# Expert logits of a fused attention and mixture-of-experts kernel: VectorE product and sum in place of a TensorE transpose and matmul, with the choice and the ranks one batch later

**Profiler page.** One profiled execution on the slowest core, in us unless ns is written; L12 is line 12 of the kernel. 1 busy time (PEld: TensorE's weight loads), 2 busy tenths in 40 slices (PEclk: granted clock), 3 DMA queues, 4 the chain that ended last, 5 costly groups with the idle time before them and its releaser, 6 DMA issues.

```text
span 888.0 us, 38737 instructions
## 1 busy us (share of the span) xinstructions
PE 838.4 (94%) x14337; PEld 558.4 (63%) x14338; DVE 534.7 (60%) x1669; ACT 610.1 (69%) x642; POOL 279.3 (31%) x492
## 2 busy tenths in 40 slices
PE   4999999999999999999999999999999999974995
PEld 3556666666666666666666666666666666644995
DVE  6446666666666666666666666666666666534543
ACT  1767777777777777777777777777777777751653
POOL 3222233332233323223333223332322333212543
PEclk8999999999999999999999999999999999985998
DMA  7546666665566665566666566666556666784772
GB/s 171 118 122 149 134 152 143 152 144 134 135 150 150 142 138 134 138 138 152 143 152 142 135 135 150 147 146 138 134 137 141 151 142 150 191 201 129 217 229 88
DMA packets 146029, 130.78 MB, mean 147 GB/s; under 512 B 67072, under 2 KB 131659, under 8 KB 145994
## 3 DMA queue, kind: packets, MB, share of 16 engines
q1 hardware_dynamic: 141330, 124.71, 59.9%
q0 software_dynamic: 3136, 5.08, 2.2%
q10 hardware_dynamic: 1528, 0.56, 0.3%
HBM read 41.24 MB, written 8.68 MB: 56 GB/s over the span
## 4 chain that ended last, share of the span: by engine, by line
PE 73%; DVE 12%; issue 8%; DMA 3%; SPq 2%; DVEq 1%; ACT 1%; POOL 0%; ACTq 0%; POOLq 0%
PE ps L1207 22%; PE ps L1168 16%; PE ps L1098 10%; PE ps L1117 8%; PE ps L1356 3%; PE ps L1370 3%; DVE arena L689 3%; PE ps L1131 2%; DMA arena<-arena 2%; PE ps L1124 2%; PE ps L1109 1%; DVE arena L696 1%; DVE arena L710 1%; SPq L456 1%; DVE y_stats L773 1%
## 5 line engine op out<-in xcount | busy, mean ns | idle before, releaser
L567 ACT ACTIVATE arena<-ps 128x1200 f32<-128x1200 f32 x512 | 571.8, 1169 | 214.0 <-PE ps L1168 213.9
L1207 PE MATMUL ps<-arena 128*17 128x200 f32 x6144 | 312.0, 336 | 0.0
L1207 PEld LDWEIGHTS ps<-arena 128*17 128x17 f32 x6144 | 154.5, 97 | 143.9 <-issue 79.5
L1168 PE MATMUL ps<-arena 64*128 64x100 bf16 x6144 | 194.0, 206 | 7.0 <-DMA arena<-arena 5.5
L1168 PEld LDWEIGHTS ps<-arena 64*128 64x128 bf16 x6144 | 154.9, 94 | 54.4 <-issue 25.7
L313 POOL TENSOR_TENSOR arena<-arena 128x512 bf16<-128x512 f32 (+1 forms) x96 | 108.5, 1130 | 111.3 <-DVE arena L696 111.2
L680 DVE CAST arena<-ps 128x512 bf16<-128x512 f32 (+1 forms) x96 | 63.3, 659 | 88.1 <-PE ps L1098 86.5
L1117 PE MATMUL ps<-wv_s,arena 128*128 128x128 f32 (+1 forms) x768 | 116.2, 291 | 0.0
L1098 PE MATMUL ps<-arena,wk_s 128*128 128x512 f32 (+1 forms) x192 | 105.6, 633 | 5.3 <-DMA arena<-in_ctxT 5.3
L710 DVE COPY arena<-ps 128x512 f32<-128x512 f32 (+1 forms) x96 | 62.1, 647 | 66.6 <-PE ps L1117 59.5
L1117 PEld LDWEIGHTS ps<-wv_s,arena 128*128 128x128 f32 (+1 forms) x768 | 92.0, 187 | 11.9 <-issue 0.3
(11 more groups left out here) (115 smaller groups left out, 628.3 us busy)
## 6 DMA issues: line engine op xcount, KB each, us to landing
arena<-arena SPq DMA_DIRECT2D x192, 192.0 KB, 3.7
arena<-arena SPq DMA_DIRECT2D x192, 169.0 KB
arena<-in_ctxT SPq DMA_DIRECT2D x64, 256.0 KB, 3.5
arena<-arena SPq DMA_DIRECT2D x380, 25.0 KB, 1.9
arena<-in_pack SPq DMA_DIRECT2D x32, 259.0 KB, 3.2
arena<-in_ctxT SPq DMA_DIRECT2D x32, 210.0 KB, 2.5
arena<-y_dram SPq DMA_DIRECT2D x32, 128.5 KB, 3.0
y_dram<-pad_s SPq DMA_DIRECT2D x8, 385.5 KB
```

The costliest lines, as they stand in the source:

```text
L567: nc.scalar.activation(probs[u % PSLOTS], ps[:, r:r + UB, 0:4 * N], ACT.Exp, scale=SCALE)\
L1168: return nc.tensor.matmul(ps[:, bank, c * N:(c + 1) * N], ks[t // HT][rows, j, t % HT * P:(t % HT + 1) * P], qs[t // HT][rows, j, :], star ...
L1207: last = nc.tensor.matmul(ps[q:q + VW, O_BANK, c:c + 2 * N], va[:, t, p, :], probs[u % PSLOTS][:, k, i * 2 * N:(i + 1) * 2 * N], start=(t ...
```

**Starting point.**

| what | value |
|---|---|
| TensorE matmul busy | 838.4 us (94%) |
| VectorE busy | 534.7 us (60%) |
| ScalarE busy | 610.1 us (69%) |
| GpSimd busy | 279.3 us (31%) |
| TensorE matmul busy from 300 to 500 us | 197.91 of 200 us, granted clock 1.00 |
| R0's transpose starts in two neighbouring batches | 450.11 and 474.04 us: 23.93 us for a batch |
| VectorE is through with both variances behind V0 | 450.22 us |
| scores behind R0 / matmul of K2 starts | 450.41 for 0.67 us / 451.07 us |
| VectorE ends the copy behind OX / starts the one of V2 | 465.10 / 466.60 us |
| VectorE has emptied V2, credit written | 467.59 us |
| matmul of O ends / VectorE adds its result (L757) | 468.11 / 468.26 for 0.29 us |
| matmul of K1 starts | 468.77 us |
| VectorE addition of 128 values in SBUF (L650) | 0.29 us |

**Computes.**

```python
x = x + attention(layernorm(x), ctx)        # 16 heads of 8, softmax over 1444, wo, bo
y = layernorm(x)                            # 3200 rows of 128
logits = y @ centroids.T                    # 8 experts
assign = argmax(logits, axis=-1)            # first of the largest
onehot = one_hot(assign, 8)
# each row goes through its own expert:
z = layernorm(y) * ln_g[e] + ln_b[e]
out = x + y + relu(z @ W1[e] + b1[e]) @ W2[e] + b2[e]
```

**Modification.** VectorE multiplies the normalized rows by all eight centroids (100 x 8 x 128 values, the centroids now laid out over 100 partitions) and sums each 128 to the logits. R0 and R1 leave TensorE, and VectorE's copy `take_yT` leaves with them. The product is made in batch b where the copy was; the sum is made in batch b+1 between OX and V2, and the choice of the expert between V2 and O. R2 moves from slot 15 to slot 9 of batch b+1, and VectorE takes it right behind the product of the next rows; the row store moves one batch later as well. The first and the last batches get orders of their own.

```diff
-JOBS = ["K0", "OT", "OX", "V2", "O", "K1", "V0", "R0", "K2", "V1", "R1", "Q", "R2"]
+JOBS = ["K0", "OT", "OX", "V2", "O", "K1", "V0", "R2", "K2", "V1", "Q"]
-SLOT = {..., "V0": 8, "R0": 9, "K2": 10, "V1": 12, "R1": 13, "Q": 14, "R2": 15}
+SLOT = {..., "V0": 8, "R2": 9, "K2": 10, "V1": 12, "Q": 14, "R3": 0, "R4": 15}
...
-        cent_s = sb("cent_s", [D, E])
+        cent_s = sb("cent_s", [N, E, D])
...
-            def take_yT(n):
-                dve.wait_ge(aux_ps, n + 1)
-                nc.vector.tensor_copy(yT[:, :], ps[:, AUX_BANK, 0:N]).then_inc(aux_free, 1)
+            def centroid_products(link):
+                link.count(nc.vector.tensor_tensor(y_cent[:, :, :], y_s[:, :].unsqueeze(1).to_broadcast([N, E, D]),
+                                                   cent_s[:, :, :], ALU.mult))
+            def add_products(link):
+                link.meet()
+                link(nc.vector.tensor_reduce(logit[:, :], y_cent[:, :, :], AX.X, ALU.add))
...
             def batch(b, par, kind, ahead=True):
...
                     take_both(job(b, "OX", kind))
...
+                if placed:
+                    add_products(clink)
                 take_values(b, 2, job(b, "V2", kind))
+                if placed:
+                    choose(clink)
                 if previous:
                     rlink = residual(b - 1, b - 1, job(b, "O", kind))
...
                 if previous:
-                    take_yT(job(b, "R0", kind))
+                    centroid_products(rlink)
+                if placed:
+                    slink = place_rows(b - 2, job(b, "R2", kind))
+                    pick_rows(par, slink)
                 if keys:
                     split_keys(b + 1, other, 2, job(b, "K2", kind))
...
-                if previous:
-                    choose(b - 1, rlink, job(b, "R1", kind))
                 if queries:
                     split_queries(b + 2, par, job(b, "Q", kind))
-                if previous:
-                    place_rows(rlink, job(b, "R2", kind))
                 copy_out(b)
-                if previous:
-                    pick_rows(other, rlink)
```

More of the change, by code:

```diff
@@ L74 @@
 O_BANK, AUX_BANK = 6, 7
-JOBS = ["K0", "OT", "OX", "V2", "O", "K1", "V0", "R0", "K2", "V1", "R1", "Q", "R2"]
-SLOT = {"K0": 0, "OT": 2, "OX": 3, "T": 3, "V2": 4, "O": 5, "K1": 6, "V0": 8, "R0": 9, "K2": 10, "V1": 12, "R1": 13,
-        "Q": 14, "R2": 15}
+JOBS = ["K0", "OT", "OX", "V2", "O", "K1", "V0", "R2", "K2", "V1", "Q"]
+SLOT = {"K0": 0, "OT": 2, "OX": 3, "T": 3, "V2": 4, "O": 5, "K1": 6, "V0": 8, "R2": 9, "K2": 10, "V1": 12, "Q": 14,
+        "R3": 0, "R4": 15}
 EARLY_BANK = {"K0": 0, "K1": 1, "K2": 2, "V0": 3, "V1": 4}
@@ L88 @@
     "first": ["K0", "T", "V2", "K1", "V0", "K2", "V1", "Q"],
+    "second": [n for n in JOBS if n != "R2"],
     "middle": JOBS,
     "late": [n for n in JOBS if n != "Q"],
-    "last": [n for n in JOBS if n[0] in "OR" or n == "V2"],
-    "after": ["OT", "OX", "O", "R0", "R1", "R2"],
-    "again": ["T", "Q", "O", "R0", "R1", "R2"],
+    "last": ["R3", "OT", "OX", "V2", "O", "R4"],
+    "after": ["OT", "OX", "O", "R2"],
+    "again": ["T", "Q", "O", "R2"],
 }
 FIRST_JOB, BASE = {}, 0
-for _kind, _batches in (("before", 1), ("first", 1), ("middle", B - 3), ("late", 1), ("last", 1),
+for _kind, _batches in (("before", 1), ("first", 1), ("second", 1), ("middle", B - 4), ("late", 1), ("last", 1),
                         ("after", 1), ("again", B)):
@@ L104, in job @@
     if kind == "middle":
-        return (b - 1) * len(JOBS) + at
+        return (b - 2) * len(JOBS) + at
     if kind == "again":
@@ L124, with build @@
 ARENA = 22116
-def build(nc, x, ctxT, wqT, wkT, wvT, woT, bo, centT, pack, w2, b2, ident, rank, headmask, lower, ids, first_row,
+def build(nc, x, ctxT, wqT, wkT, wvT, woT, bo, cent, pack, w2, b2, ident, rank, headmask, lower, ids, first_row,
           prefix, tile_row, pad_row, out):
@@ L163, in build @@
         y_stats, y_mv, y_var, y_rstd = (sb(n, [N, w]) for n, w in (("y_stats", 6), ("y_mv", 2), ("y_var", 1), ("y_rstd", 1)))
-        x1_s, y_s, yT = sb("x1_s", [N, D]), sb("y_s", [N, D]), sb("yT", [D, N])
+        x1_s, y_s = sb("x1_s", [N, D]), sb("y_s", [N, D])
+        y_cent, logit = sb("y_cent", [N, E, D]), sb("logit", [N, E])
         lmax, lfirst, slot_f = (sb(n, [N, 1]) for n in ("lmax", "lfirst", "slot_f"))
@@ L233, in build @@
                   ("wq", wq_s[:, :], wqT), ("wv", wv_s[:, :], wvT), ("bo", bo_s[:, :], bo),
-                  ("wo", wo_s[:, :], woT), ("cent", cent_s[:, :], centT), ("lower", lower_s[:, :, :], lower),
+                  ("wo", wo_s[:, :], woT), ("cent", cent_s[:, :, :], cent), ("lower", lower_s[:, :, :], lower),
                   ("rank", rank_s[:, :], rank), ("run", run[:, :], first_row),
@@ L259, in build @@
         o_copied, o_steps = sems("o_copied o_steps")
-        r_chain, r_var_in, r_std, r_norm, r_hot, r_slot, r_id, p_chain, rp_chain = sems(
-            "r_chain r_var_in r_std r_norm r_hot r_slot r_id p_chain rp_chain")
+        r_chain, slot_chain, r_var_in, r_std, r_norm, r_hot, r_slot, r_id, p_chain, rp_chain = sems(
+            "r_chain slot_chain r_var_in r_std r_norm r_hot r_slot r_id p_chain rp_chain")
         y_var_in, y_std, yp_chain, z_done, r_row = sems("y_var_in y_std yp_chain z_done r_row")
@@ L275, in build, with __init__, count @@
         f_T_ps, f_T, f_h_ps, f_hid, f_y_ps, f_half, f_o_done = sems("f_T_ps f_T f_h_ps f_hid f_y_ps f_half f_o_done")
-        X_STEPS, R_STEPS, Q_STEPS, O_STEPS = 2, 8, 2, 3
+        X_STEPS, R_STEPS, Q_STEPS, O_STEPS, S_STEPS = 2, 8, 2, 3, 3
         block = stack.enter_context(nc.Block())
         class Chain:
-            def __init__(self, eng, s, i, per):
-                self.eng, self.s, self.i, self.per, self.n = eng, s, i, per, 0
-            def __call__(self, ins):
+            def __init__(self, eng, s, i, per, done=0):
+                self.eng, self.s, self.i, self.per, self.n = eng, s, i, per, done
+            def count(self, ins):
                 self.n += 1
@@ L289, in __call__, with meet @@
                 ins.then_inc(self.s, 1)
+            def meet(self):
                 self.eng.wait_ge(self.s, self.i * self.per + self.n)
+            def __call__(self, ins):
+                self.count(ins)
+                self.meet()
         @block.gpsimd
@@ L358, in store_rows, with batch @@
                                              rows[par][:, :], None).then_inc(row_stored[par], 16)
-            def batch(b, other, rows_before, ahead):
+            def batch(b, other, rows_before, ahead, stores=True):
                 last_part(b + 1, other, 0)
@@ L371, in batch @@
                 last_part(b + 1, other, 2)
-                if rows_before is not None:
-                    store_rows(b - 1, b - 1, other)
+                if stores:
+                    store_rows(b - 2, b - 2, 1 - other)
             query_norm(0)
@@ L379, in _ @@
             query_norm(2)
-            batch(0, 1, None, True)
+            batch(0, 1, None, True, False)
             for name in ("ids", "pad"):
@@ L386, in _ @@
                                     pad_s[k * P // 2:(k + 1) * P // 2, :]).then_inc(row_stored[k], 16)
-            with pool.Fori(0, B // 2 - 2) as i:
-                batch(i * 2 + 1, 0, i, True)
+            batch(1, 0, 0, True, False)
+            with pool.Fori(0, B // 2 - 3) as i:
                 batch(i * 2 + 2, 1, i, True)
+                batch(i * 2 + 3, 0, i + 1, True)
+            batch(B - 4, 1, B // 2 - 3, True)
             batch(B - 3, 0, B // 2 - 2, False)
@@ L393, in _ @@
             check_sums(B - 2)
+            store_rows(B - 3, B - 3, 1)
             row_norm(B - 2)
@@ L501, in _ @@
             batch(0, 1, "first")
+            batch(1, 0, "second")
             with sp.Fori(0, B // 2 - 3) as i:
-                batch(i * 2 + 1, 0, "middle")
                 batch(i * 2 + 2, 1, "middle")
-            batch(B - 5, 0, "middle")
+                batch(i * 2 + 3, 0, "middle")
             batch(B - 4, 1, "middle", False)
@@ L783, in y_norm, with choose @@
                                         ALU.subtract, ALU.mult).then_inc(r_row, 1)
-            def take_yT(n):
-                dve.wait_ge(aux_ps, n + 1)
-                nc.vector.tensor_copy(yT[:, :], ps[:, AUX_BANK, 0:N]).then_inc(aux_free, 1)
[L789 to L795, removed]
+            def centroid_products(link):
[4 more added lines that the diff above has]
+                link(nc.vector.tensor_reduce(logit[:, :], y_cent[:, :, :], AX.X, ALU.add))
+            def choose(link):
+                link(nc.vector.tensor_reduce(lmax[:, :], logit[:, :], AX.X, ALU.max))
+                link(nc.vector.tensor_scalar(leq[:, :], logit[:, :], lmax[:, :], None, ALU.is_equal))
                 link(nc.vector.tensor_tensor(lrank[:, :], leq[:, :], rank_s[:, :], ALU.mult))
@@ L798, in choose, with place_rows @@
```

(68 more changed lines are left out.)

**After the run.** The edit cost 2.3% of the run time.

The kernel takes 909.68 us (median of four runs, 907.34 to 910.34) against 888.88 us of the kernel before (886.91 to 889.63): a ratio of 1.0233, 95% interval 1.0219 to 1.0247, or 20.8 us more. The profiled execution is the fastest of the four, at 907.34 us.

A forecast was written before the change was run, and what follows sets the result against it. TensorE, busy 197.91 of 200 us, was taken to bound the middle. -0.17 + 0.6 + 0.3, about 0.7 us a batch, makes 20 us over 29 batches; with 1.5 us at the end 910 us, taken as 908, range 892 to 918.

The forecast's parts named there:

- The jobs taken off TensorE: TensorE, each batch: R0 and R1 leave, 0.57 us less; R2 costs its 0.45 us in full at slot 9.
- R2's old slot: Slot 15, which R2 leaves: scores there already wait for ScalarE's exponentials, so only 0.05 us a batch is won.
- K2's wait: Shared bank: VectorE's product, estimated at 1.2 us, runs before R2 is taken, so K2 starts 0.6 us later a batch.
- K1's wait: Shared bank: the 1.1 us choice precedes the addition of O, so K1 starts 0.3 us later a batch.
- The sum is free: VectorE ahead of V2: the sum of the products, 1.2 us, fits into a gap of 1.5 us.
- The whole: All per-batch terms: -0.17 + 0.6 + 0.3, about 0.7 us more a batch, 20 us over 29 batches.
- The end: End of the kernel: product and sum in one chain replace transpose, copy and matmul, adding about 1.5 us.
- The other side: Neither bank wait appears, slot 15 gives back R2's time, 0.57 us a batch won, about 873 us; chance of faster 0.10.

**Why the prediction was right: the jobs left TensorE, and the bank's waits took their place.**

The time was forecast at 908 us, within 892 to 918, and 909.68 us was measured. Direction, size and main mechanism held; most of the terms were off, and that the time came out this close is in part luck, as the paragraph on the whole shows.

**The main cause.** TensorE is nearly full before (197.91 of 200 us). Between the units of attention it does its side jobs, each in a slot of its own, and all of them pass through one PSUM bank in a fixed order: a job waits until VectorE has read the one before it. The change put VectorE's new work in front of two readings of that bank, those of R2 and O (the output of attention), so that the key jobs behind them, K2 and K1, started 0.36 and 0.23 us later in each batch. It also moved R2, the products that count the rows, from a slot where they were free to one where they are paid. With the 1.19 us product put behind the reading of R2 the kernel took 896.45 us; with the choice of the expert put behind the reading of O it took 902.78 us; with both, 892.35 us, so the two orders are worth 17.3 of the 20.8 us. With R2 also back in its old slot 15 it took 873.19 us, 15.6 us less than before the change. These kernels have the same instructions as the changed one, but for their semaphores.

**The jobs taken off TensorE.** 0.57 us a batch were counted for the transpose of the rows and the matmul of their logits, and 0.45 us for R2, which comes into the transpose's slot. Start to start, slot 13 lost 0.28 us with the logits, as counted (0.27). In slot 9 the transpose held TensorE 0.23 us up to the scores and R2 holds it 0.45 us; with the waits ahead of them, the way from the weighted sums to the scores went from 1.65 to 1.91 us. That is 0.26 us more, where 0.15 were counted: the transpose was worth 0.23 us and not 0.30, and R2 started 0.13 us behind the credit of the bank (457.72 to 457.85), the transpose 0.06 us behind it. Why R2 starts later isn't shown.

**R2's old slot gives nothing back.** Slot 15, which R2 left, was to win 0.05 us a batch; none came. Without R2 the way from the last weighted sums to the scores fell from 1.59 to 1.15 us, and from those scores to K0 it rose from 0.74 to 1.19 us: together 2.33 us before and 2.34 after. The second half of these scores starts 0.05 us behind the end of an exponential of 1.17 us. With both orders mended, putting R2 back into slot 15 saved 19.2 us, and the way from the weighted sums to K0 was 2.33 us again.

**K2's wait.** The key job K2 was to wait 0.6 us a batch, since VectorE makes its product before it reads R2. 0.36 us were measured (1.03 us from the scores to K2, 0.67 before), and with the product behind the reading the 0.36 us were gone. The product took 1.19 us, as estimated from the rows (1.2). What was mis-sized is how VectorE's instructions follow each other: the product began 0.08 us before the variance ahead of it ended (457.81 against 457.89), and the reading of R2 began 1.11 us after the product's start, not 1.2. R2 itself also began 0.07 us later than counted, as said above. So K2 started 1.48 us after R2 began (457.85 to 459.33), where 1.7 us were counted. The page "VectorE: DVE Perf Modes" of the Trainium skill (section "The TRN2 errata") gives (N + 151) / 0.96 ns for an fp32 `tensor_tensor` addition. By it I estimate 1224 ns for 1024 values; the product of this trace took 1191 ns, 3% less, and 1216 ns in the median of the run that has it behind the reading of R2.

**K1's wait.** The key job K1 was to wait 0.3 us a batch, since VectorE chooses the expert before it reads O. 0.23 us were measured (0.89 us from the scores to K1, 0.66 before). The choice took 1.09 us (451.03 to 452.12), as before.

**The sum is free.** VectorE's sum of the products was said to fit into its gap ahead of V2, the values' last job. It took 1.21 us, and VectorE still waited 0.49 us behind it.

**The whole.** 0.7 us a batch over 29 batches was forecast, 20 us: 0.9 us of waits less 0.17 us of TensorE's own work. The slots read above give 0.36 and 0.23 us of waits and next to nothing for TensorE's own work (0.26 us more in slot 9, 0.28 less in slot 13, none in slot 15), so waits that were forecast too long stand against savings that did not come. The mean over 25 batches rose by 0.58 us (24.06 to 24.63). A single batch showed 0.75 us (24.68 us, from K1 to K1, against the 23.93 us that were read before), but the mean batch of before is longer than the one that was read.

The end was forecast to cost 1.5 us. Of the 3.1 us behind the last of the 25 batches, 0.6 us fall ahead of the last addition of O (82.0 us before, 82.6 after), and 2.5 us behind it. In the chain there, product and sum take 2.42 us up to the choice (814.75 to 817.17), where copy and logits took 0.76 us (799.79 to 800.55): 1.7 us of it. The rest of it, about 0.8 us, was not traced to an instruction.

The profiled executions differ by 17.5 us and the medians by 20.8; the profiled one after is the fastest of its four. The traces account for the 17.5 us; that the median came within 2 us of the forecast is in part luck.

**The other side.** The way to a faster kernel was that neither wait appears and slot 15 gives back R2's time, so that 0.57 us a batch are won, with about 873 us. Once the orders were mended neither wait appeared, but slot 15 gave nothing back: that kernel took 892.35 us. 873.19 us were reached by leaving R2 where it was, and that this is the same number is chance. That kernel's mean batch is 0.76 us shorter than before (23.30 against 24.06), since slot 9 without the transpose has no wait for V0's bank either: 1.15 us from the weighted sums to the scores, where it was 1.65. With the 0.28 us of slot 13 that makes 0.78. In turn, the stretch behind the last of the 25 batches is 5.3 us longer (178.7 against 173.4 us); why, no run shows.

**What to carry to other kernels.**

Where jobs of a full engine share one bank, ask of each instruction given to the reading engine which bank's release stands behind it; put the reading first and the long private work after it, or into a gap that the timeline shows. Before a job is moved or taken out, look at what its slot waits for next: in front of scores that wait for the exponentials 0.45 us of matmuls were free, and in another slot the same matmuls cost 0.81 us, 0.36 of it a wait for the bank. A batch read from one place in the trace is a sample; an instruction that occurs once a batch, first to last, gives the mean.

**What was not expected of the hardware.**

GpSimd's addition of two 100 x 1 operands, 191 ns before, took 1142 ns in the median while VectorE ran its 1191 ns product of two SBUF tensors, and 191 ns again when the product was put behind R2's reading. GpSimd's instruction starts 0.09 us behind VectorE's (457.90 and 457.81 us) and ends 0.04 us behind it (459.04 and 459.00). The page "SBUF — State Buffer" of the Trainium skill (section "SBUF: two separate sides") says that an instruction of VectorE with two SBUF inputs and one of GpSimd that reads SBUF contend for a shared pair of ports, and that whichever starts first has it for its whole instruction while the other is blocked. The trace agrees, with 0.95 us more for GpSimd. VectorE paid nothing: its product took 1191 ns here and 1216 ns where GpSimd was not held up. The kernel with R2 back in slot 15 has GpSimd held up in the same way (1144 ns) and still took 873.19 us, with no matmul of TensorE waiting from 300 to 700 us, so GpSimd's delay was not what cost the time.
